# Attention block with adaptive norm and routed experts: a change to the order of loads, the first batch's halves, the engine of two norms, and the last batch's tail

## The chip, the cores and the metric

One core of one Trainium2 chip. TensorE multiplies, VectorE (DVE), ScalarE (ACT) and GpSimd (POOL) do the rest, SyncE (SP) issues every DMA. Each engine runs its own program in order and meets the others at semaphores. The metric is the device time in microseconds of one execution. Times below count from the first instruction of the profiled execution.

## What is computed

```python
x = L0_attn_x                                   # (4, 512, 128) f32
mod = (silu(c) @ wmod).reshape(4, 6, 1, 128)    # sa, ca, ga, sb, cb, gb
ga = (2 * (ga >= 0) - 1) * maximum(abs(ga), 0.25)      # the same for gb
h = layernorm(x) * (1 + ca) + sa
x = x + ga * attention(h)      # 16 heads of 8, causal, bias -|i-j| * slope, then Wo
h = layernorm(x) * (1 + cb) + sb
e = argmax(h @ gate_w.T)       # one of 8 experts
x = x + gb * (h + h @ expert_w[e].T)
```

## The kernel before

There are 4 batches of 512 tokens (four tiles of 128) and 16 heads, worked in 8 pairs, so 32 pairs in all. The program of every engine is the same list of places `(g, k)`: `g` is a step, `k` one of three places in it. At step `g` TensorE makes the scores of pair `g` once to find each row's maximum (pass a: `score_a`, `a_bank`, three PSUM banks, read by VectorE in `pass_a_max`, L1006) and, four steps later (`LAG = 4`), once more transposed with the bias, the mask and the maximum as extra rows (pass b: `score_b`, `b_bank`, two banks), so that ScalarE can take the exponential straight from PSUM (`exps`, L837). GpSimd zeroes the half above the diagonal (L492). The product with the values runs per two pairs (`values`, L695), into `v_bank`.

Queries and keys are each split into three bfloat16 parts, whose products give the f32 score. The parts of a batch are stored to DRAM and fetched back in the rows that the scores want (`store_parts`, `fetch_parts`, on SyncE, at the places in `STORE` and `FETCH`). For batch 0 there is no time for this: the first two pairs (`EARLY = 2`) are placed by TensorE with a matrix of ones and zeros (`place_sb`, L727) and copied by ScalarE and VectorE.

The side work of a batch (norm, query, key, value, maxima, attention output, output product, second norm, gate, experts) hangs at places of the steps, by hand, in `SIDE`, `SIDE_LAST`, `ONEHOT`, `CHOSEN`, `FEED`, `MASK_DVE`, `MASK_POOL`, `N1_*` and `N2_*`. A `task` uses the one PSUM bank `side`: TensorE fills it (`fill` waits until the task before has been read), ScalarE or VectorE empties it. A norm is: statistics (`begin_stats`, L901), aggregates and a first root from bits (`begin_root`), three Newton steps of four operations on GpSimd (`newton_steps`, L462 to L465), four subtract-and-multiply operations on VectorE (`end_norm`, L948), and four transposes on TensorE. The first and the last norm do their Newton steps on VectorE, in nine dependent operations (L933 to L936).

The start is a chain: x, the product of `silu(c)` with all six parts of `wmod` (L711, twelve passes), fills that keep TensorE busy (`keep_clock`, L604), norm of batch 0, transposes (L530), hT (L792), query and key product, the split on VectorE (L1045 to L1049), placement. The statistics and root of batch 1 come on VectorE at place (0, 0), its norm at (1, 0); the gates are made on VectorE ahead of the split and turned into rows at (1, 0).

The second norm of the last batch, the last gate and the last attention output are tasks like the others (`SIDE_LAST`), each over 512 columns. The experts of batches 0 to 2 go through masked inputs (`feed_expert`, L541, eight per batch, into `e_bank`); those of the last batch come as eight full products (L778), from which VectorE picks by predicate (L1121). The eight feeds of batch 2 lie between and behind the last value products (`FEED_LAST`).

Of the kernel before, what the change touches and what calls it, by code (L numbers as in the profile page):

```python
# [31 lines left out]
def adaln_block(nc, x, wqT, wkT, wvT, woT, gwT, ewT, cT, wmod, qrows, krows, place, ident, identb, causal,  # L32
# [21 lines left out]
    EARLY = 2  # L54
# [8 lines left out]
    FILL_START, FILL_NORM, FILL_AFTER, FILL_PLACE, FILL_TASK = 10, 4, {"norm1": 3, "key": 2}, 2, 1  # L63
    FILL_BACK = 2
# [13 lines left out]
    SIDE = {(0, 0): [("norm2", 2)], (0, 2): [("gate", 2)], (1, 2): [("norm1", -1)], (2, 0): [("expert_back", 3)],  # L78
# [3 lines left out]
    SIDE_LAST = {(8 * B, 0): [("norm2", B - 2)], (8 * B, 2): [("gate", B - 2)], (8 * B + 2, 0): [("expert_back", B - 3)],  # L82
                 (8 * B + 2, 2): [("ew_rows", 0)], (8 * B + 5, 2): [("attn", B - 1)],
                 (8 * B + 6, 1): [("outproj", B - 1)], (8 * B + 8, 0): [("norm2", B - 1)],
                 (8 * B + 8, 1): [("gate", B - 1)]}

    ONEHOT, CHOSEN = (1, 0), (1, 2)
# [14 lines left out]
    LAST = 8 * B + 9  # L102
# [6 lines left out]
    BACK_LAST = (8 * B + 8, 0)  # L109

# [5 lines left out]
    def batch_at(place, g, k, ahead, last=B):  # L116

        b = g // 8 + ahead
        return b if (g % 8, k) == place and g >= 0 and 0 <= b < last else None

    def masks(g, k, pool):

        b = g // 8 - 2
        if not 0 <= b < B - 1:
            return []
        if b == B - 2:
            return [] if pool else [(b, e) for e in MASK_LAST.get((g % 8, k), [])]
        return [(b, e) for e in (MASK_POOL if pool else MASK_DVE).get((g % 8, k), [])]

    def feed(g, k, early=0):  # L130

        g, k = divmod(3 * g + k + early, 3)
        b = g // 8 - 2
        e = (FEED_LAST if b == B - 2 else FEED).get((g % 8, k))
        return (b, e) if e is not None and 0 <= b < B - 1 else None

    def tasks(g, k):

        found = []
        if g < 0:  # L140
            return [(name, 0) for name in ("norm1", "query", "key", "value")] if k == 0 else []
        if (g - LAG) % 2 == 1 and k == 1 and 0 <= (g - LAG - 3) // 2 < NP // 2:
            found.append(("heads_back", (g - LAG - 3) // 2))
# [12 lines left out]
    BY_DVE = {"ew_rows", "heads_back", "outproj", "gate", "expert_back"}  # L156
# [17 lines left out]
    NORMS = [("norm1", 0)]  # L174
    for g in range(LAST):
        for k in range(3):
            if batch_at(N1_ROOT, g, k, 1) is not None:
                NORMS.append(("norm1", g // 8 + 1))
            if batch_at(N2_ROOT, g, k, -1, B - 1) is not None:
                NORMS.append(("norm2", g // 8 - 1))  # L180
    NORMS.append(("norm2", B - 1))

    ctx = ExitStack()
    with ctx:
# [32 lines left out]
        rstd = sb("rstd", [128, TT])  # L217
        newton = sb("newton", [128, TT])
# [59 lines left out]
        loaded_place = sem("loaded_place")  # L278
# [5 lines left out]
        loaded_attn = sem("loaded_attn")  # L284
# [40 lines left out]
        onehot_ready = sem("onehot_ready")  # L325
        onehot_turned = sem("onehot_turned")
# [11 lines left out]
        LOADED_ATTN, LOADED_W = 16 * 3, 16 * 4  # L338
# [110 lines left out]
        def _(pool):  # L449
# [8 lines left out]
            def newton_steps(n):  # L458

                pool.wait_ge(rsqrt_begun, n)  # L460
                for step in range(3):
# [4 lines left out]
                    if step < 2:  # L466
                        link(last)
# [733 lines left out]
```

## Time and profile before

| | |
|---|---|
| median of 2 runs | 238.72 us (237.06 to 240.38) |
| the profiled execution | 239.55 us, of which its span 237.8 us |
| mean granted TensorE clock | 0.932 of full speed |
| busy in the span | TensorE 83%, VectorE 79%, ScalarE 57%, GpSimd 37% |
| DMA | 20.98 MB, 88 GB/s over the span |

The profile is of one execution. Busy shares are means over stages with different limits, so stretches are read one by one. A row of the timeline gives the start, the time, the engine, the line and the operation; "x4" means that so many were put together, and the time is that of all.

### The profile page before, as it was taken

The page shows a single profiled execution, that of the slowest core. Times are in us where ns is not written, and L with a number is a line of the kernel's source. Part 1 is how long each engine was busy: PE and PEld are TensorE (multiplying, and loading weights), DVE is VectorE, ACT ScalarE, POOL GpSimd, SP SyncE. Part 2 cuts the span into 40 slices and gives each one's busy share as a digit, 9 for nine tenths or more (in the row PEclk, how much of TensorE's full clock was granted, in tenths as well). Part 3 has the DMA queues.
Part 4 walks back from the last instruction along what each step waited for, and adds up shares of the span by engine and source line. Part 5 has one row for each costly group of instructions (what it writes and reads, how often), then busy time and mean ns, then how long its engine had stood idle before and what let it go on. Part 6 is the DMA issues. An engine that isn't in the chain of part 4 may idle for free.

```text
span 237.8 us, 6204 instructions
## 1 busy us (share of the span) xinstructions
PE 198.0 (83%) x2090; PEld 109.2 (46%) x2093; DVE 186.8 (79%) x794; ACT 135.5 (57%) x271; POOL 87.8 (37%) x174
## 2 busy tenths in 40 slices
PE   6965997889767878779689999888899978979793
PEld 2633222545334355446344554465445535535393
DVE  3678879667996877999979969989998981375675
ACT  8144126636658786748686656786765757841200
POOL 0002118622442892266239924622523472210000
PEclk9799589555999999979999999999999999999998
DMA  5969973866000276700403964006000000510011
GB/s 155 181 204 266 213 130 132 132 182 90 4 1 6 80 164 160 138 0 4 178 6 135 216 131 57 1 6 223 3 4 0 4 1 4 199 28 0 0 47 44
DMA packets 16656, 20.98 MB, mean 88 GB/s; under 512 B 1881, under 2 KB 13553, under 8 KB 16113
## 3 DMA queue, kind: packets, MB, share of 16 engines
q1 hardware_dynamic: 16624, 20.59, 36.0%
q8 instruction: 17, 0.28, 0.5%
q14 instruction: 15, 0.11, 0.2%
HBM read 13.08 MB, written 7.36 MB: 86 GB/s over the span
## 4 chain that ended last, share of the span: by engine, by line
PE 47%; DVE 21%; issue 11%; ACT 10%; DMA 5%; SPq 2%; POOL 1%; DVEq 0%
PE v_bank L695 10%; DVE scored L1006 9%; PE e_bank L541 7%; PE b_bank L656 7%; PE side L530 6%; ACT probs L837 6%; PE a_bank L646 3%; DVE normed L948 3%; DMA q_stack<-maxT 2%; PE side L589 2%; PE side L566 2%; PE side L594 2%; DMA wmod_sb<-wmod 2%; DVE maxima L1006 1%; DVE stats L901 1%
## 5 line engine op out<-in xcount | busy, mean ns | idle before, releaser
L1006 DVE CUSTOM_DVE_ANT_0 scored<-a_bank,causal_sb 128x512 bf16<-128x512 f32 (+3 forms) x256 | 111.8, 486 | 20.3 <-PE a_bank L646 19.5
L837 ACT ACTIVATE probs<-b_bank 128x512 f32<-128x512 f32 x178 | 84.8, 522 | 32.0 <-PE b_bank L656 30.5
L656 PE MATMUL b_bank<-q_stack,k_stack 63*128 63x128 bf16 (+2 forms) x414 | 56.4, 253 | 17.9 <-ACT probs L837 8.9
L492 POOL TENSOR_SCALAR_AFFINE_SELECT probs<-probs 128x512 f32<-128x512 f32 x64 | 40.3, 654 | 64.8 <-ACT probs L837 64.8
L646 PE MATMUL a_bank<-k_stack,q_stack 54*128 54x128 bf16 (+3 forms) x256 | 60.5, 324 | 3.8 <-DVE maxima L1006 2.5
L656 PEld LDWEIGHTS b_bank<-q_stack,k_stack 63*128 63x128 bf16 (+1 forms) x414 | 26.0, 97 | 53.3 <-ACT probs L837 34.3
L695 PE MATMUL v_bank<-probs,v_aug 128*32 128x128 f32 (+2 forms) x896 | 47.4, 339 | 0.5 <-ACT probs L837 0.5
L695 PEld LDWEIGHTS v_bank<-probs,v_aug 128*32 128x32 f32 x896 | 23.8, 113 | 19.0 <-issue 12.5
L541 PE MATMUL e_bank<-masked,ew_sb 128*128 128x512 f32 x48 | 25.0, 617 | 0.0
L646 PEld LDWEIGHTS a_bank<-k_stack,q_stack 54*128 54x128 bf16 x256 | 18.9, 96 | 11.6 <-DVE maxima L1006 5.8
L1006 DVE DVE_READ_ACCUMULATOR2_ANT maxima<- 128x1 f32 x256 | 21.1, 82 | 0.0
L1074 DVE TENSOR_TENSOR masked<-h2T,chosen 128x512 f32<-128x512 f32 x18 | 14.3, 824 | 0.0
L462 POOL TENSOR_TENSOR newton<-rstd 128x4 f32<-128x4 f32 x18 | 3.6, 198 | 28.3 <-DVE rstd L923 27.3
L474 POOL TENSOR_TENSOR parts<-proj,parts 128x512 bf16<-128x512 f32 x6 | 6.9, 1156 | 18.0 <-ACT parts L806 18.0
L818 ACT ACTIVATE maxT<-side 8x512 bf16<-8x512 bf16 x16 | 9.3, 582 | 6.4 <-PE side L530 6.0
L530 PE MATMUL side<-ident_sb,headsT 128*128 128x128 f32 x64 | 10.4, 286 | 3.0 <-ACT headsT L869 2.5
L869 ACT ACTIVATE headsT<-v_bank 128x512 f32<-128x512 f32 x16 | 9.6, 602 | 4.3 <-PE v_bank L695 4.3
L530 PEld LDWEIGHTS side<-ident_sb,headsT 128*128 128x128 f32 x64 | 6.9, 144 | 7.0 <-issue 6.1
L792 ACT ACTIVATE hT<-side,mod_sb 128x512 f32<-128x512 f32 x4 | 3.1, 777 | 11.8 <-PE side L530 11.8
L530 PE MATMUL side<-ident_sb,normed 128*128 128x128 f32 x32 | 6.2, 326 | 4.2 <-DVE normed L948 4.2
L541 PEld LDWEIGHTS e_bank<-masked,ew_sb 128*128 128x128 f32 x48 | 7.5, 189 | 3.6 <-issue 2.7
L804 ACT ACTIVATE proj<-side 128x512 f32<-128x512 f32 x6 | 3.6, 597 | 9.2 <-PE side L568 6.4
(130 smaller groups left out, 248.0 us busy)
## 6 DMA issues: line engine op xcount, KB each, us to landing
parts_scratch<-parts SPq DMA_DIRECT2D x8, 384.0 KB, 2.5
chosen<-onehot_scratch SPq DMA_DIRECT2D x3, 1024.0 KB, 4.6
q_stack<-parts_scratch SPq DMA_DIRECT2D x6, 384.0 KB, 5.8
k_stack<-parts_scratch SPq DMA_DIRECT2D x6, 384.0 KB, 5.6
parts_scratch<-parts SPq DMA_DIRECT2D x8, 256.0 KB, 2.8
parts_scratch<-parts SPq DMA_DIRECT2D x8, 128.0 KB, 2.8
q_stack<-maxT SPq DMA_DIRECT2D x64, 2.0 KB
out<-result SPq DMA_DIRECT2D x3, 256.0 KB, 3.7
```

The source lines that it names most:

```text
L492: nc.gpsimd.affine_select(out=diag, in_=diag, compare_op=ALU.is_ge, fill=0.0, base=0, pattern=[[0, TT], [1, 128]], channel_multiplier=-1)\
L530: last = nc.tensor.transpose(dst[:, 128 * t:128 * t + 128], src(t), idn)
L541: nc.tensor.matmul(e_bank[:, :], ew_sb[:, e, :], masked[:, e, :], start=(e == 0), stop=(e == E - 1)).then_inc(experts_fed, 1)
L646: return nc.tensor.matmul(a_bank[(6 * g + 2 * k + h) % AB][:, at:at + keys], q_stack[b % 2][lo:lo + R_MAX, q0:q0 + 128], k_stack[b % 2][lo ...
L656: return nc.tensor.matmul(bank_of_b(6 * g + 2 * k + h)[:, at:at + cols], k_stack[b % 2][lo:hi, k0:k0 + 128], q_stack[b % 2][lo:hi, q0:q0 + ...
L695: last = nc.tensor.matmul(v_bank[32 * c:32 * c + 32, 128 * qt:128 * qt + cols], v_aug[:, b % 2, kt, 4 * quad + c, :], probs[:, u % 2, c, a ...
L818: ins = nc.scalar.activation(maxT[:, n % 2, :], side[0:8, 0:256].bitcast(bf16), ACT.Copy)
L837: nc.scalar.activation(probs[:, u % 2, 2 * (g % 2) + par, P_AT[k]:P_AT[k] + WIDTH[k]], bank_of_b(n)[:, 0:WIDTH[k]], ACT.Exp).then_inc(b_em ...
L869: nc.scalar.activation(headsT[:, :], v_bank[:, :], ACT.Copy).then_inc(v_emptied, 1)
L948: last = nc.vector.tensor_scalar(normed[:, t, :], src[:, t, :], meanvar[:, t, 0:1], rstd[:, t:t + 1], ALU.subtract, ALU.mult)
L1006: last = nc.vector.tensor_tensor_reduce(out=scored[:, n % 4, at:at + keys], in0=a_bank[n % AB][:, at:at + keys], in1=causal_sb[:, T - keys:T],
L1074: nc.vector.tensor_tensor(masked[:, e, :], h2T[:, b % 2, :], chosen[:, e, :], ALU.mult)\
```

## The change

Start. The loads are issued in another order, two of them in two parts; the norm of batch 0 signals each tile; hT, query and key are made in halves of 256 tokens, the second half's transposes in `a_bank[1]`; only the first two parts of `wmod` are multiplied ahead of the norm. Two Newton steps on VectorE give way to one step of higher order (7 operations, not 9). ScalarE takes the middle part of query and key. Batch 1's statistics and root come ahead of the split, with Newton on GpSimd. The value product of batch 0 moves behind place (0, 1), the other four parts of `wmod` to (1, 0), the gates to GpSimd, their rows to (2, 2). No fills stand behind norm and first key but seven behind key.

Steps. The norms in between are done by ScalarE, in two halves at the two places of `N1_END` and `N2_END`, with `x * rstd + shift`; GpSimd makes `shift`, so it has 14 operations in place of 12. ScalarE's part of norm1 and key comes later by some places (`LATER`). The gate moves from `side` to `e_bank`. One mask per batch goes from VectorE to GpSimd. The fetch of the query parts follows the maxima; store and fetch of the key parts are later. Feeds are grouped anew.

Tail. From the last value product on, everything is written out by hand, in halves of two tiles; all eight feeds of batch 2 stand between its pieces. The last expert's product is cut in two.

```diff
-    FILL_START, FILL_NORM, FILL_AFTER, FILL_PLACE, FILL_TASK = 10, 4, {"norm1": 3, "key": 2}, 2, 1
+    FILL_START, FILL_NORM, FILL_AFTER, FILL_PLACE, FILL_TASK = 10, 4, {"key": 7}, 2, 1
...
-    FEED = {(4, 0): 0, (4, 1): 1, (4, 2): 2, (5, 1): 3, (5, 2): 4, (6, 2): 5, (7, 0): 6, (7, 1): 7}
-    MASK_DVE = {(3, 0): [0], (3, 2): [2], (4, 0): [3], (4, 2): [4], (5, 0): [5]}
-    MASK_POOL = {(3, 0): [1], (5, 0): [6], (6, 0): [7]}
+    GATE, ONEHOT, CHOSEN = (0, 2), (1, 0), (1, 2)
+    LATER = {"norm1": (2, 0), "key": (4, 0)}
+    FEED = {(4, 0): [0], (4, 2): [1, 2], (5, 1): [3], (6, 2): [4, 5], (7, 0): [6], (7, 1): [7]}
+    MASK_DVE = {(3, 0): [0], (3, 2): [2], (4, 0): [3], (4, 2): [4]}
+    MASK_POOL = {(3, 0): [1], (5, 0): [5, 6], (6, 0): [7]}
...
-    N1_STATS, N1_ROOT, N1_END = (7, 0), (0, 0), (1, 0)
-    N2_STATS, N2_ROOT, N2_END = (6, 1), (6, 2), (7, 2)
-    STORE, FETCH = {(3, 2): 0, (4, 2): 1}, {(4, 0): 0, (5, 0): 1}
+    N1_STATS, N1_ROOT, N1_END = (7, 0), (0, 0), [(1, 0), (1, 1)]
+    N2_STATS, N2_ROOT, N2_END = (6, 1), (6, 2), [(7, 1), (7, 2)]
+    STORE, FETCH = {(3, 2): 0, (5, 0): 1}, {(4, 2): 0, (6, 0): 1}
...
+            sp.dma_start(wmod_sb[:, 0:2 * D], wmod[:, 0:2 * D]).then_inc(loaded_mod, 16)
             sp.dma_start(ident_sb[:, :], ident).then_inc(loaded_ident, 16)
-            sp.dma_start(wmod_sb[:, :], wmod).then_inc(loaded_mod, 16)
-            for dst, src in ((wq_sb[:, :], wqT), (wk_sb[:, :], wkT), (wv_sb[:, :], wvT)):
-                sp.dma_start(dst, src).then_inc(loaded_attn, 16)
-            sp.dma_start(place_sb[:, :, :, :, :], place).then_inc(loaded_place, 16)
+            sp.dma_start(wq_sb[:, :], wqT).then_inc(loaded_wq, 16)
+            sp.dma_start(wk_sb[:, :], wkT).then_inc(loaded_wk, 16)
+            sp.dma_start(x_sb[:, 1, :, :], x[1].rearrange("(t p) d -> p t d", p=128)).then_inc(loaded_x1, 16)
+            sp.dma_start(place_sb[:, 0, :, :, :], place[:, 0, :, :, :]).then_inc(loaded_place[0], 16)
...
             sp.dma_start(causal_sb[:, :], causal).then_inc(loaded_causal, 16)
+            sp.dma_start(place_sb[:, 1, :, :, :], place[:, 1, :, :, :]).then_inc(loaded_place[1], 16)
+            sp.dma_start(wv_sb[:, :], wvT).then_inc(loaded_wv, 16)
+            sp.dma_start(wmod_sb[:, 2 * D:6 * D], wmod[:, 2 * D:6 * D]).then_inc(loaded_mod_rest, 16)
             sp.dma_start(identb_sb[:, :], identb).then_inc(loaded_identb, 16)
-            sp.dma_start(x_sb[:, 1, :, :], x[1].rearrange("(t p) d -> p t d", p=128)).then_inc(loaded_x1, 16)
...
+            def normalise(n, src, half):
+                act.wait_ge(rstd_ready, n)
+                act.wait_ge(side_filled, USE[NORMS[n - 1]] + 1)
+                for t in (2 * half, 2 * half + 1):
+                    last = nc.scalar.activation(normed[:, t, :], src[:, t, :], ACT.Identity, bias=shift[:, t:t + 1],
+                                                scale=rstd[:, t:t + 1])
+                if half:
+                    last.then_inc(norm_done, 1)
...
+            dve.wait_ge(loaded_x1, 16)
+            begin_stats(x_sb[:, 1, :, :])
+            begin_root(1)
             for s, name in ((0, "query"), (1, "key")):
                 dve.wait_ge(side_by_act, by_act(name, 0))
...
+            for s in range(2):
+                dve.wait_ge(first_split, s + 1)
+                nc.vector.tensor_tensor(parts[:, s, 0 if s else 2, :], rest[:, s, :], parts[:, s, 1, :], ALU.subtract)\
+                    .then_inc(parts_done[s], 1)
...
+            feed_expert(FEED_HEADS, B - 2)
+            dve, act = emptied(len(USES))
+            pe.wait_ge(side_by_dve, dve)
+            pe.wait_ge(side_by_act, act)
+            pe.wait_ge(b_emptied, 6 * NP)
+            for half in range(2):
+                pe.wait_ge(last_heads, half + 1)
+                half_turned(HEADS_BANKS, lambda t: headsT[:, 128 * t:128 * t + 128], half, last_heads_turned)
+            feed_expert(FEED_DIVIDE, B - 2)
+            for half in range(2):
+                pe.wait_ge(last_attn, half + 1)
+                half_turned(ATTN_BANKS, lambda t: attn[:, t, :], half, last_attn_turned)
+            feed_expert(FEED_ATTN, B - 2)
...
+            for e in FEED_NORM:
+                feed_expert(e, B - 2)
...
+            act.wait_ge(experts_fed, E * (B - 1))
+            nc.scalar.activation(backT[:, :], e_bank[:, :], ACT.Copy, scale=gates[:, 1, B - 2:B - 1]).then_inc(e_emptied, 1)
...
```

## Rows read from the trace of the kernel before

**Rows 1.** Timeline up to the first scores: start us, us, engine, line, operation, tile.

```profile
6.12 1.60 PE L711 MATMUL e_bank<-c_silu,wmod_sb 128*128 128x4 f32 x12 [1.26 <-DMA wmod_sb<-wmod]
...
7.35 0.16 DVE L936 SCALAR_TENSOR_TENSOR rstd<-newton,rstd 128x4 f32<-128x4 f32 x1
...
7.55 1.11 DVE L948 TENSOR_SCALAR normed<-x_sb,meanvar,rstd 128x128 f32<-128x128 f32 x4
...
9.24 1.06 PE L530 MATMUL side<-ident_sb,normed 128*128 128x128 f32 x4
...
12.35 0.60 ACT L806 ACTIVATE parts<-side 128x512 bf16<-128x512 f32 x1 [1.23 <-PE side L566]
...
12.98 0.69 DVE L1045 SCALAR_TENSOR_TENSOR rest<-side,parts 128x512 f32<-128x512 f32 x1 [2.68 <-ACT parts L806]
...
15.96 0.69 DVE L1049 TENSOR_TENSOR parts<-rest,parts 128x512 bf16<-128x512 f32 x1
...
18.77 0.69 DVE L1006 CUSTOM_DVE_ANT_0 scored<-a_bank,causal_sb 128x512 bf16<-128x512 f32 x1 [0.51 <-PE a_bank L646]
...
20.00 0.87 DVE L901 BATCH_NORM_STATS2 stats<-x_sb 128x6 f32<-128x128 f32 x4
```

**Rows 2.** Page, part 2: granted TensorE clock in 40 slices.

```profile
PEclk9799589555999999979999999999999999999998
```

**Rows 3.** Windows, one per step or run of steps; columns as in the first line.

```profile
core 0: us, PE busy (x) PEld busy (x) DVE busy (x) ACT busy (x) POOL busy (x), PEclk, DMA share, GB/s
18.77:38.63 19.86, 16.85 (x80) 6.22 (x80) 17.40 (x83) 5.59 (x10) 5.79 (x15) 0.83 0.83 164
42.82:61.03 18.21, 16.50 (x158) 8.98 (x155) 12.47 (x58) 10.32 (x22) 5.75 (x11) 0.57 0.69 132
65.35:72.22 6.87, 4.80 (x75) 2.79 (x71) 6.21 (x25) 4.16 (x9) 2.92 (x9) 1.00 0.00 1
72.22:87.42 15.20, 11.69 (x154) 5.82 (x154) 11.91 (x52) 11.71 (x26) 10.42 (x13) 1.00 0.27 79
99.53:105.67 6.14, 4.69 (x50) 2.26 (x42) 6.00 (x29) 2.84 (x7) 3.53 (x14) 0.78 0.11 14
111.24:116.75 5.51, 4.44 (x62) 2.39 (x52) 5.21 (x25) 3.46 (x8) 1.22 (x2) 1.00 0.34 118
...
189.43:194.31 4.88, 4.85 (x52) 2.02 (x44) 4.39 (x22) 2.95 (x8) 3.54 (x14) 1.00 0.00 1
```

**Rows 4.** Timeline of the tail.

```profile
210.94 1.12 PE L541 MATMUL e_bank<-masked,ew_sb 128*128 128x512 f32 x2
...
211.99 1.51 PE L695 MATMUL v_bank<-probs,v_aug 128*32 128x256 f32 x40
...
218.11 4.46 PE L541 MATMUL e_bank<-masked,ew_sb 128*128 128x512 f32 x10
...
226.48 2.92 PE L778 MATMUL a_bank<-ew_gated,h2T 128*128 128x128 f32 x24
...
234.67 0.76 DVE L1125 TENSOR_TENSOR final<-picked,x 128x256 f32<-128x256 f32 x2
```

**Rows 5.** Groups by line and form, ScalarE: busy us, mean ns.

```profile
L837 ACT ACTIVATE probs<-b_bank 128x256 f32<-128x256 f32 x60 | 20.5, 372 | 9.5 <-PE b_bank L656 9.1
...
L792 ACT ACTIVATE hT<-side,mod_sb 128x512 f32<-128x512 f32 x4 | 3.1, 777 | 11.8 <-PE side L530 11.8
```

**Rows 6.** Chain of waits, 40 to 50 us.

```profile
44.65 4.87 DMA q_stack<-maxT
```

**Rows 7.** Timeline, VectorE, step 9.

```profile
66.64 2.04 DVE L948 TENSOR_SCALAR normed<-x_sb,meanvar,rstd 128x128 f32<-128x128 f32 x4
```

**Rows 8.** Timeline, ScalarE and GpSimd, step 15.

```profile
100.22 1.17 ACT L837 ACTIVATE probs<-b_bank 128x512 f32<-128x512 f32 x2
...
102.73 0.20 POOL L465 TENSOR_TENSOR rstd<-rstd,newton 128x4 f32<-128x4 f32 x1
```

**Rows 9.** Page, part 6: DMA issues, median us to landing.

```profile
x_sb<-x SPq DMA_DIRECT2D x2, 256.0 KB, 5.4
```

More of the change, by code:

```diff
@@ L114, in value_step, with batch_at @@
         return (u, late // 2) if 0 <= u < NP // 2 and late % 2 == 0 else None
-    def batch_at(place, g, k, ahead, last=B):
+    def batch_at(place, g, k, ahead, last=B, first=0):
         b = g // 8 + ahead
-        return b if (g % 8, k) == place and g >= 0 and 0 <= b < last else None
+        return b if (g % 8, k) == place and g >= 0 and first <= b < last else None
     def masks(g, k, pool):
@@ L140, in tasks @@
         if g < 0:
-            return [(name, 0) for name in ("norm1", "query", "key", "value")] if k == 0 else []
-        if (g - LAG) % 2 == 1 and k == 1 and 0 <= (g - LAG - 3) // 2 < NP // 2:
+            return [(name, 0) for name in ("norm1", "query", "key")] if k == 0 else []
+        if (g, k) == (0, 1):
+            found.append(("value", 0))
+        if (g - LAG) % 2 == 1 and k == 1 and 0 <= (g - LAG - 3) // 2 < NP // 2 - 1:
             found.append(("heads_back", (g - LAG - 3) // 2))
@@ L171, in by_act @@
         return emptied(USE[name, n] + 1)[1]
[L174 to L181, printed above, removed]
+    NORMS = [("norm1", 0), ("norm1", 1)] + [root_at(g, k) for g in range(LAST) for k in range(3) if root_at(g, k)] \
+        + [("norm2", B - 1)]
     ctx = ExitStack()
@@ L531, in turned, with gate @@
                 return last
+            def gate(bank, n):
+                for t in range(TT):
+                    last = nc.tensor.matmul(bank[:, E * t:E * t + E], h2T[:, n % 2, 128 * t:128 * t + 128],
+                                            gw_sb[:, :], start=True, stop=True)
+                return last
             def feed_expert(e, b):
@@ L544, in task @@
             def task(name, n):
-                if (name, n) != ("key", 0):
+                if (name, n) not in (("query", 0), ("key", 0)):
                     fill((name, n))
-                if (name, n) == ("gate", 0):
-                    pe.wait_ge(loaded_w, LOADED_W)
                 if (name, n) == ("maxima", 0):
@@ L590, in task @@
                                                 wo_gated[:, n, :], start=True, stop=True)
-                if name == "gate":
-                    pe.wait_ge(side_by_act, by_act("norm2", n))
-                    for t in range(TT):
-                        last = nc.tensor.matmul(side[:, E * t:E * t + E], h2T[:, n % 2, 128 * t:128 * t + 128],
-                                                gw_sb[:, :], start=True, stop=True)
                 if name == "expert_back":
@@ new lines, in _ @@
+            feed_expert(FEED_ATTN, B - 2)
+            for half in range(2):
+                pe.wait_ge(last_attnT, half + 1)
+                for t in (2 * half, 2 * half + 1):
+                    at = 128 * (t - 2 * half)
+                    last = nc.tensor.matmul(OUT_BANKS[half][:, at:at + 128], attnT[:, 128 * t:128 * t + 128],
+                                            wo_gated[:, B - 1, :], start=True, stop=True)
+                last.then_inc(last_out, 1)
+            for e in FEED_NORM:
+                feed_expert(e, B - 2)
@@ new lines, in _ @@
+            for half in range(2):
+                pe.wait_ge(last_normed, half + 1)
+                half_turned(ATTN_BANKS, lambda t: normed[:, t, :], half, last_normed_turned)
+            pe.wait_ge(e_emptied, B - 1)
+            turned(v_bank, lambda t: backT[:, 128 * t:128 * t + 128], ident_sb[:, :]).then_inc(back_filled, 1)
+            for half in range(2):
+                pe.wait_ge(last_h2T, half + 1)
+                for t in (2 * half, 2 * half + 1):
+                    last = nc.tensor.matmul(side[:, E * t:E * t + E], h2T[:, (B - 1) % 2, 128 * t:128 * t + 128],
+                                            gw_sb[:, :], start=True, stop=True)
@@ L779, in _ @@
+            last.then_inc(last_gate, 1)
+            for n, (e, first, end, bank) in enumerate(PIECES):
+                if bank is v_bank:
+                    pe.wait_ge(back_added, 1)
+                if bank is side:
+                    pe.wait_ge(onehot_ready, B)
+                if n == E:
+                    pe.wait_ge(selected, 1)
+                for t in range(first, end):
+                    last = nc.tensor.matmul(bank[:, 128 * t:128 * t + 128],
                                             h2T[:, (B - 1) % 2, 128 * t:128 * t + 128], ew_gated[:, e, :],
@@ L875, in _ @@
                         .then_inc(e_emptied, 1)
+                before = feeds(g, k)
                 if batch_at(ONEHOT, g, k, -2, B - 1) is not None:
@@ new lines, in _ @@
+            for half in range(2):
+                mine = slice(2 * half, 2 * half + 2)
+                dve.wait_ge(last_out, half + 1)
+                link(nc.vector.tensor_tensor(x1[:, b % 2, mine, :],
+                                             OUT_BANKS[half][:, 0:256].rearrange("p (t d) -> p t d", t=2),
+                                             x_sb[:, b, mine, :], ALU.add))
+                begin_stats(x1[:, b % 2, :, :], range(2 * half, 2 * half + 2))
+            begin_root(norms)
```

377 lines of the change are left out of this document (233 added, 144 removed).

## Prediction

> **What bounds the kernel now.** I read the page first, then the clock line, the timeline of the first 20 us, a table of the steps (a step is one value of `g`: the score pass of one head pair beside the second pass of the pair four steps earlier), and the timeline of the last 26 us. Three stages have three limits.
>
> - Ramp, 0 to 18.77 us: one chain, with nothing to hide behind. Weight product, norm, transposes, hT, query, three-part split, placement, first scores [rows 1]. TensorE is at its lower level, 1.2 GHz, for part of it, as the digit 5 in the clock line shows [rows 2].
> - Steps, 18.77 to about 213.5 us: VectorE and TensorE take turns as the limit. VectorE is busy for 6.21 of 6.87 us in step 9, 6.00 of 6.14 in step 15, 5.21 of 5.51 in step 17; TensorE for 4.85 of 4.88 in step 31 [rows 3]. ScalarE has 1.9 to 3.3 us left in each of these (2.0 in step 23, which repeats step 15).
> - Tail, from the end of the last value products (211.99 + 1.51 = 213.50): again one chain, 24.3 us long [rows 4].
>
> **Ramp, up to the first score.** Each term is a shift against the rows before [rows 1].
> 1. Newton on VectorE becomes 3 + 4 dependent steps where 9 stood; they follow each other in 0.2 us (the last starts at 7.35, the norm at 7.55), so the norm starts 0.4 earlier, at 7.15.
> 2. The transposes start now at 9.24, though the norm's four tiles end at 8.66, as the fills that keep the clock up stand behind 12 weight products (6.12 to 7.72). Only 4 of these 12 stay ahead; at their 0.13 each they are done near 6.4, and the fills by 7.5 to 8.2. The tiles are signalled one by one, so the transposes run from 7.5 to about 8.7, against 10.30: -1.6.
> 3. hT in halves: the first half needs only two tiles. A 256-column ScalarE copy is 0.37 us against 0.60 for 512, and hT's form with two per-partition operands is 0.78 for 512 [rows 5], so a half is about 0.55. Query can begin near 8.8 and end near 10.3 (now just before the copy at 12.35), as the first query half runs beside the second half of hT; the key product follows to about 11.6.
> 4. Split: now VectorE does three dependent instructions for each of the two, from 12.98 to 16.65. With the middle cast on ScalarE (0.6) VectorE keeps two of 0.69 for each. Query part 10.3 to 10.9, remainder to 11.6; key part 11.6 to 12.2, remainder to 12.9; ScalarE's cast of it to 13.55, last subtraction to 14.25. Now that end is 16.65: -2.4.
> 5. From there to the first score is 2.1 us now (16.65 to 18.77) and stays so. I take -2.3. The bounds: -0.6, if only the Newton step and the fill slack count and TensorE stays low longer; -3.3, if query and key run at the higher level throughout.
>
> The loads: the same bytes in another order, two issues more. All the first loads together must land in any order by the time at which they do now, and batch 1's rows of x are issued before the placement matrix. I cost this at nothing, with a rival below.
>
> **Ramp, steps 0 to 3** (19.86 us now, VectorE busy 17.40, clock 0.83 [rows 3]). Batch 1's statistics (from 20.00, 0.9) and root (four aggregates and three dependent steps, 1.0) stand between the first and second group of scores [rows 1]; they move to where VectorE waits for the query: -1.9. Its norm (1.1, as at 7.55) goes to ScalarE, idle there (5.59 of 19.86 busy): -1.1. Against this the value product (8 passes, 1.1) comes into step 0 and the later weight products (8 x 0.13) into step 1; they stand in front of scores on TensorE: +1.0 to +2.1; I take 1.4, since the fills can give way. Sum -1.6; bounds 0 and -3. So step 4 starts 3.9 us earlier.
>
> **Steps 4 to 8.** SyncE now issues batch 1's query fetch before the second set of maxima, and waits for the store first; that DMA lands at 49.52, and in the chain of waits TensorE's second pass of step 6 stands right behind it [rows 6]. The change fetches after the maxima. What is late next is TensorE's value product, done 0.5 earlier: -0.5. Bounds 0 and -3: the clock is 0.57 in steps 5 to 7, 18.21 us, against 15.20 for steps 10 to 12 at full clock [rows 3]; with the DMA wait gone a full clock would show.
>
> **Norms to ScalarE** (steps 9, 15, 17, 23, 31). Each takes four instructions off VectorE: 2.04 us in step 9 [rows 7], about 1.1 elsewhere. ScalarE gets four ACTIVATEs of 128 columns; no row has this form. Nearest: 0.37 for 256 columns; the two per-partition operands add 0.18 (0.78 against 0.60) [rows 1, 5]; by the slope, 0.26 + 0.18 = 0.44 each, 0.9 per half. From both sides: 0.19 and 0.55.
> - Step 9: VectorE falls to 4.2, and the first copy hT no longer stands before the exponentials; ScalarE has 4.16 + 1.8 of 6.87. -1.2.
> - Step 17: the same with 3.46 + 1.8 of 5.51: -0.6.
> - Steps 15, 23, 31: here ScalarE waits for GpSimd. In step 15 its exponentials of the middle place end at 101.39, the last Newton step at 102.93; two more 0.28 us steps make it 103.5 [rows 8]. So 2.1 us of waiting, 1.3 in the other two by the same rows there. Queued behind it are the exponentials of the last place, and behind those TensorE's next banks. VectorE's relief pays most of it: I take +0.4 each, +1.2; bounds -1.5 and +3.4.
> - One mask from VectorE to GpSimd: its step is full on TensorE, -0.3 (0 to -0.8).
>
> The Trainium skill, "SBUF — State Buffer", section on who interferes with whom, says that some VectorE instructions and GpSimd lock each other out of a shared port while ScalarE waits for nobody. Step 9's 2.04 against 1.11, with GpSimd at work beside it, agrees; by that rule the whole 2.04 would come back there, and the sum would be 0.8 lower.
>
> **Tail.** The first expert feed (210.94, 1.1 us) stands before the last value products now [rows 4]; it moves behind them: -1.1. From their end: feed 0.9, then halves: head transposes to 1.5, division to 2.2 beside feed 1, attention transposes to 3.0, output product to 4.9, statistics to 6.1 (now 6.4), root 2.4 (now 2.8). But the last five feeds (4.46 us, one stretch [rows 4]) end only at 9.2, and the backT copy (0.7) stands before h2T on ScalarE; the gate ends at 11.6, and the experts begin there, not at 13.0: -1.4. At the end the last mask and add are done in halves: 0.85 after TensorE's last product, now about 1.5 (a mask of 0.7 and two adds, 0.76 [rows 4]): -0.7. Sum -3.2; bounds -1 and -5.
>
> **Sum.** -2.3 -1.6 -0.5 -1.2 -0.6 +1.2 -0.3 -3.2 = -8.5 on the profiled execution's 239.55 (span 237.8 and 1.7 around it): 231.05. The median of the two runs, 238.72, lies 0.83 below that execution; so 230.2.
>
> **The rivals.**
> 1. The clock. TensorE was at its lower level for some 32 us (twice 1 - 0.932 of the span), three slices of 5.9 of them in a row from 41.6 on [rows 2], behind step 4, where the second pass sets in. The price is 18.21 - 15.20 = 3.0 us for that stretch. Gone: 227.2. Another such stretch, as the fills after the norm are fewer: 233.2. For: the change moves TensorE's idle times. Against: step 4 itself stays as it is. 12% each.
> 2. VectorE, in order, waits for batch 1's x before it can take the first query remainder. This load takes 5.4 us to land now [rows 9]; issued near 3.7 it lands at 9.1, and statistics and root (1.9) end at 11.0: just in time. If it lands two us later, the first score comes 2 us later: 232.2, or 233.5 with step 4 also held. 14%.
> 3. ScalarE takes VectorE's place as the limit. Waits 2.1 + 1.3 + 1.3 + 0.1 and 20 x 0.44 = 13.6 us, against 11.9 of idle ScalarE in the five steps [rows 3]. If all is passed on and the relief of VectorE is worth nothing, -3.9 -0.5 -3.2 + 13.6 = +6: 244.7, slower. It decides from the point where more than 7.6 us are passed on. For: GpSimd's end lies behind ScalarE's arrival in three steps. Against: the gaps. 4%. The Trainium skill, "ScalarE: Activation LUTs", rules for kernel authors, says to do add and multiply on VectorE and to budget about 0.3 us plus 0.83 ns per element; by that 20 x 0.41 = 8.1 us (an estimate from that page) stand where I have 8.8. No row here has the instruction.
> 4. The tail saves nothing but its last halves, as the feeds fill it: 232.7. 6%.
>
> **How the numbers follow.** The forecast has 52%. The limit between faster and same is 2%, about what a measurement of this kernel can tell: 233.9. Above it lie rival 3, half of rival 2's upper end, and sums of the weak bounds: 18%, of which 4% slower. The range takes the forecast's terms at their bounds in part (-4.5, +4) and rivals 1, 2 and 4: 225.0 to 235.5.
>
> **What would show it.** Right: first score near 16.4, step 4 near 34.7; VectorE without norms from step 1 on; ScalarE idle before its first normalise in step 15 for about 2 us; the maxima's DMA landing before TensorE asks; first expert product of the tail 11 to 12 us after the last value product. Wrong: the query remainder waiting for a load, ScalarE near 95% in steps 15 and 23, a second long stretch at 0.5 in the clock line.

## The result, and the profile after

| | before | changed |
|---|---|---|
| median | 240.69 us (10 runs) | 235.91 us (11 runs) |
| ratio, 95% interval | | 0.9865 [0.9815, 0.9914] |
| the profiled execution read below | 239.55 us, span 237.8, clock 0.932 | 237.00 us, span 235.3, clock 0.949 |

The change is worth 1.35% by the ratio, where I forecast 3.6% (230.2 against 238.72), and the median lies just above a range that ends at 235.5. Some executions of a kernel are some per cent longer than its others: the ratios leave these out and the medians do not, and the first profile of the changed kernel (238.79 us; the rows here are those of a second one, taken beside the experiments) and the profiles of experiments 2, 3, 5, 6 and 8 were taken in such executions.

The forecast was the sum -8.5 on the profiled execution; here it is -2.55. I cut both executions at the starts of steps (VectorE's first read of a step's scores) and set the stages beside the terms. Steps past 31 have no such read; step 35 is cut at the exponential that ScalarE starts at 207.3 (before) and 206.3 (changed). Differences are taken before rounding. The last column is experiment 4, told further down.

| stage | before, us | changed, us | difference | forecast | changed, SyncE's places as before |
|---|---|---|---|---|---|
| to the first score | 18.8 | 16.8 | -1.9 | -2.3 | 15.6 |
| steps 0 to 3 | 19.9 | 18.3 | -1.6 | -1.6 | 18.0 |
| **steps 4 to 8** | 26.7 | 29.0 | **+2.3** | **-0.5** | 25.2 |
| step 9 | 6.9 | 6.5 | -0.4 | -1.2 | 6.0 |
| steps 10 to 14 | 27.3 | 27.1 | -0.2 | 0 | 27.1 |
| **steps 15 and 16** | 11.7 | 13.3 | **+1.6** | +0.4 | 11.9 |
| step 17 | 5.5 | 5.5 | 0 | -0.6 | 5.5 |
| steps 18 to 34 | 90.6 | 89.7 | -0.8 | +0.5 | 89.7 |
| step 35 to the end | 30.5 | 28.9 | -1.6 | -3.2 | 29.0 |

**Ramp.** Timeline of the changed kernel up to the first score (start, us, engine, line, operation, tile), against [rows 1]:

```profile
6.90 1.87 PE L654 MATMUL v_bank<-idle_sb 128*128 128x512 bf16 x4
...
7.26 1.11 DVE L1109 TENSOR_SCALAR normed<-x_sb,meanvar,rstd 128x128 f32<-128x128 f32 x4
8.41 0.87 DVE L1057 BATCH_NORM_STATS2 stats<-x_sb 128x6 f32<-128x128 f32 x4
8.56 0.63 PE L598 MATMUL side<-ident_sb,normed 128*128 128x128 f32 x2
...
11.77 0.69 DVE L1201 SCALAR_TENSOR_TENSOR rest<-side,parts 128x512 f32<-128x512 f32 x1 [1.47 <-ACT parts L914]
...
16.84 0.69 DVE L1173 CUSTOM_DVE_ANT_0 scored<-a_bank,causal_sb 128x512 bf16<-128x512 f32 x1 [0.51 <-PE a_bank L696]
```

It is the chain of before, shorter link by link: the transposes begin at 8.56 instead of 9.24, the first query remainder at 11.77 instead of 12.98, and batch 1's statistics stand right behind the norm, so its x [rows 9] kept nobody waiting. The first four fills take 1.87 us here and 1.02 us in experiment 4, though the granted clock reads 1.00 from 6 to 9 us in both; what makes the difference is not shown.

**The loss.** The changed kernel's chain of waits around step 8 (start, us, what), of which [rows 6] shows the counterpart two steps earlier, at step 6 of the kernel before:

```profile
42.98 7.75 DMA parts_scratch<-parts
...
50.75 0.32 SPq L412
...
51.63 0.59 SPq L461
...
53.48 4.63 DMA q_stack<-maxT
...
58.15 0.28 PE b_bank L706
```

Nothing in it is arithmetic. The key parts' store takes until 50.73, only then does SyncE issue the key fetch (L412), behind it the maxima (L461), and TensorE begins step 8 at the moment when the last of these small DMAs has landed. The same stands at step 16. In the list of waits (us in total, times, longest):

```profile
PE b_bank L706 <- DMA q_stack<-maxT: 6.7, 3, 3.3
...
ACT normed L943 <- POOL shift L494: 3.8, 3, 2.1
```

The second line is the wait that I had priced (2.1, 1.3 and 1.3, so 4.7 in all). Waits like the first I had announced as gone; 3.3 us of it stand at step 8, 2.3 at step 16 and 1.1 at step 4.

**Windows** of the changed kernel, for [rows 3]; the clock column (PEclk, 1.00 is 2.4 GHz) shows what follows the wait:

```profile
core 0: us, PE busy (x) PEld busy (x) DVE busy (x) ACT busy (x) POOL busy (x), PEclk, DMA share, GB/s
...
50.50:58.90 8.40, 4.34 (x70) 2.63 (x66) 5.06 (x24) 3.37 (x8) 1.65 (x3) 0.93 0.56 96
58.90:64.10 5.20, 4.49 (x45) 2.21 (x43) 4.36 (x23) 3.26 (x8) 3.33 (x13) 0.50 0.01 3
...
104.90:111.00 6.10, 6.10 (x77) 3.84 (x78) 5.19 (x28) 4.41 (x10) 3.98 (x16) 0.72 0.01 3
111.00:116.60 5.60, 4.51 (x62) 2.40 (x54) 4.43 (x22) 4.56 (x12) 1.25 (x3) 1.00 0.34 110
```

In step 7 (50.5 to 58.9) TensorE is busy for 4.34 of 8.40 us. After it, in step 8, the granted clock is 0.50, that is 1.2 GHz, and the step takes 5.20 us; at full clock it takes 4.40 (experiment 4).

**Tail** of the changed kernel, against [rows 4]:

```profile
208.18 4.29 POOL L543 TENSOR_TENSOR masked<-h2T,chosen 128x512 f32<-128x512 f32 x3
...
208.93 2.38 PE L745 MATMUL v_bank<-probs,v_aug 128*32 128x384 f32 x56
209.21 5.02 DVE L1226 TENSOR_TENSOR masked<-h2T,chosen 128x512 f32<-128x512 f32 x5
...
214.15 0.20 DVE L1255 RECIPROCAL inv_sum<-side 128x8 f32<-128x8 f32 x1
...
223.93 2.92 PE L875 MATMUL a_bank<-ew_gated,h2T 128*128 128x128 f32 x24
...
231.30 0.44 DVE L1285 COPY_PREDICATED picked<-choice,side 128x256 f32<-128x256 int32 x1
...
232.58 0.42 DVE L1291 TENSOR_TENSOR final<-picked,x 128x256 f32<-128x256 f32 x1
```

The value products end at 211.31. VectorE, which should divide the last heads then, is still at five masks: they take 1.0 us each, the first of them beside GpSimd's three, where eight with GpSimd idle took 0.61 each in the kernel before (4.89 us from 210.20). So the first reciprocal starts 2.84 us after the values, and the experts start 12.62 us after them (12.98 before, 11.6 forecast). At the end, VectorE comes to the last halves at 231.30, 0.6 us after TensorE began its last piece, and needs four operations for them: the last add ends 1.7 us after that, against 1.5 us for the three operations of before.

### The profile page after: what moved, and what is told of

Its sections match the earlier page's. It is cut to its first block, busy times and chain, and to the rows that moved or that the text cites. A ratio compares the mean times of both kernels' runs of the same rounds, so it can differ in the third digit from the quotient of the medians.

```text
span 237.1 us, 6229 instructions
## 1 busy us (share of the span) xinstructions
PE 201.2 (85%) x2095; PEld 112.5 (47%) x2097; DVE 175.9 (74%) x751; ACT 144.0 (61%) x305; POOL 97.0 (41%) x196
## 4 chain that ended last, share of the span: by engine, by line
PE 39%; ACT 15%; DVE 14%; DMA 13%; issue 9%; SPq 5%; POOL 2%; DVEq 0%; ACTq 0%
PE v_bank L745 9%; ACT probs L956 8%; PE b_bank L706 7%; DMA parts_scratch<-parts 6%; DMA q_stack<-maxT 6%; PE side L566 4%; DVE scored L1173 4%; SPq L461 3%; PE e_bank L583 3%; PE a_bank L696 2%; DVE masked L1226 2%; PE side L623 2%; PE e_bank L571 2%; ACT normed L943 2%; PE side L626 1%
## 5 line engine op out<-in xcount | busy, mean ns | idle before, releaser
L706 PE MATMUL b_bank<-q_stack,k_stack 63*128 63x128 bf16 (+2 forms) x414 | 58.8, 261 | 19.3 <-ACT probs L956 7.7
L528 POOL TENSOR_SCALAR_AFFINE_SELECT probs<-probs 128x512 f32<-128x512 f32 x64 | 39.2, 638 | 64.0 <-ACT probs L956 64.0
L696 PE MATMUL a_bank<-k_stack,q_stack 54*128 54x512 bf16 (+3 forms) x256 | 62.0, 328 | 1.4 <-ACT k_stack L978 0.8
L706 PEld LDWEIGHTS b_bank<-q_stack,k_stack 63*128 63x128 bf16 (+1 forms) x414 | 26.7, 99 | 54.0 <-ACT probs L956 30.7
L745 PE MATMUL v_bank<-probs,v_aug 128*32 128x128 f32 (+2 forms) x896 | 48.6, 347 | 0.5 <-ACT probs L956 0.5
L583 PE MATMUL e_bank<-masked,ew_sb 128*128 128x512 f32 x48 | 24.2, 612 | 0.0
L500 POOL TENSOR_TENSOR parts<-proj,parts 128x512 bf16<-128x512 f32 x6 | 7.0, 1161 | 19.9 <-ACT parts L914 19.9
L543 POOL TENSOR_TENSOR masked<-h2T,chosen 128x512 f32<-128x512 f32 x11 | 14.4, 1328 | 0.0
L1226 DVE TENSOR_TENSOR masked<-h2T,chosen 128x512 f32<-128x512 f32 x13 | 11.5, 908 | 0.0
L654 PE MATMUL v_bank<-idle_sb 128*128 128x512 bf16 x21 | 7.1, 498 | 1.1 <-POOL idle_sb L504 1.1
L488 POOL TENSOR_SCALAR minus_mean<-meanvar 128x4 f32<-128x4 f32 x6 | 1.3, 223 | 15.5 <-DVE rstd L1079 15.5
L943 ACT ACTIVATE normed<-x,shift,rstd 128x128 f32<-128x128 f32 x12 | 5.3, 488 | 3.7 <-POOL shift L494 3.7
```

Of the source, the lines that this page charges most:

```text
L528: nc.gpsimd.affine_select(out=diag, in_=diag, compare_op=ALU.is_ge, fill=0.0, base=0, pattern=[[0, TT], [1, 128]], channel_multiplier=-1)\
L543: nc.gpsimd.tensor_tensor(masked[:, e, :], h2T[:, b % 2, :], chosen[:, e, :], ALU.mult)\
L583: nc.tensor.matmul(e_bank[:, :], ew_sb[:, e, :], masked[:, e, :], start=(e == 0), stop=(e == E - 1)).then_inc(experts_fed, 1)
L696: return nc.tensor.matmul(a_bank[(6 * g + 2 * k + h) % AB][:, at:at + keys], q_stack[b % 2][lo:lo + R_MAX, q0:q0 + 128], k_stack[b % 2][lo ...
L706: return nc.tensor.matmul(bank_of_b(6 * g + 2 * k + h)[:, at:at + cols], k_stack[b % 2][lo:hi, k0:k0 + 128], q_stack[b % 2][lo:hi, q0:q0 + ...
L745: last = nc.tensor.matmul(v_bank[32 * c:32 * c + 32, 128 * qt:128 * qt + cols], v_aug[:, b % 2, kt, 4 * quad + c, :], probs[:, u % 2, c, a ...
```

## The experiments

All edits are to the changed kernel unless it says otherwise. "Before" is run beside each of them.

**1. The changed kernel again.** No edit.

> The changed kernel once more, beside the three that edit it. All theories: 0.985 to 0.99 of the kernel before. Theory 1 (SyncE's order: the key fetch stands ahead of the maxima's DMAs): TensorE waits for the maxima 3 to 4 us at the start of step 8 and 1.5 to 2.5 us at the start of step 16, again in this execution. Theory 3 (only the clock, at random): the long stretch at the lower level from 104.4 to 118.1 us stands elsewhere or is gone in this execution.

Measured: 236.10 us, 0.9896 [0.9845, 0.9947]. Its profile is the one read above. The waits of the first profile (3.4 us at step 8, 2.0 at step 16) are there again (3.3 and 2.3); the stretch at the lower clock behind step 15 shrank to step 16 (0.72 in the window above). So the waits belong to the kernel, and the long stretch belonged to the first execution.

**2. The key's store ahead of the query's fetch.**

```diff
-    STORE, FETCH = {(3, 2): 0, (5, 0): 1}, {(4, 2): 0, (6, 0): 1}
+    STORE, FETCH = {(3, 2): 0, (4, 2): 1}, {(4, 2): 0, (6, 0): 1}
```

> The key's store goes in front of the query's fetch, so that it lands earlier and the key fetch (and the maxima behind it) isn't held up. Theory 1: TensorE's waits for the maxima at steps 8 and 16 fall from 5.9 us in all to under 1; the key fetch is issued near 44 instead of 49.4; time 3.4 + 2.0 us less than the changed kernel, and up to 2 more if the stretch at the lower clock level behind step 15 goes with them: 0.965 to 0.977 of the kernel before. Theory 2 (ScalarE's norms eat the gain): no change to the changed kernel, 0.983 to 0.99. Theory 3 (clock at random): waits gone, but the time within 1.5 us of the changed kernel.

Measured: 234.07 us, 0.974 [0.9666, 0.9814]. SyncE's timeline:

```profile
39.92 1.39 SPq L396 DMA_DIRECT2D parts_scratch<-parts  x3
41.35 1.22 SPq L412 DMA_DIRECT2D q_stack<-parts_scratch  x2
43.70 0.82 SPq L412 DMA_DIRECT2D k_stack<-parts_scratch  x2
48.61 13.84 SPq L461 DMA_DIRECT2D q_stack<-maxT  x6
```

The key fetch is issued at 43.7, as expected, and the maxima at 48.61 with nothing of SyncE's in their way. Yet TensorE still waits 2.78 us for them at step 8, until 56.56. The time fell into the range expected (0.965 to 0.977), and the wait at step 16 to 0.8 us, but the waits at the two steps were expected under 1 us in all and measured 3.6. With that falls my first form of theory 1 (SyncE stands at a wait, so the maxima are issued late). The DMA issues of the two kernels (tile, KB each, median us to landing) show what holds instead, first the changed kernel's, then this one's:

```profile
k_stack<-parts_scratch SPq DMA_DIRECT2D x2, 384.0 KB, 6.0
```

```profile
k_stack<-parts_scratch SPq DMA_DIRECT2D x2, 384.0 KB, 10.0
```

The key fetch is issued 7 us earlier and lands 2.4 us earlier (55.44, not 57.88): for the rest it stands in line behind the query fetch, which lands at 49.49.

**3. The maxima ahead of the key's fetch.** The same line; only what it becomes is shown from here on.

```diff
+    STORE, FETCH = {(3, 2): 0, (5, 0): 1}, {(4, 2): 0, (6, 2): 1}
```

> The key's fetch goes behind the maxima of the same step instead of ahead of them. Theory 1: the maxima's DMAs are issued near 48.3 and TensorE no longer waits for them, but the key fetch is issued near 50.8 and lands some 6 us later, near 57: the first scores of step 8 wait for the key stack instead, so little is gained, 0.978 to 0.99 of the kernel before. If the key's landing had slack of its own: 0.965 to 0.975. Theory 2: 0.983 to 0.99.

Measured: 244.29 us, 0.9953 [0.9878, 1.0027]. The maxima no longer hold TensorE at step 8, but it sits idle for 3.53 us all the same, and starts at 59.87; the two parts of the key fetch were issued at 52.69 and 53.14, and the second landed at 59.67. The key stack takes the place of the maxima, as expected, at a price that is not below the expected one (0.978 to 0.99).

So the second form of theory 1: **the stores and fetches of a batch are one chain on the DMA engines, 15 to 19 us long from the issue of the query fetch until TensorE has the last of what it needs, whatever order SyncE gives them.** 41.02 to 58.11 in the changed kernel, 41.35 to 56.56 in experiment 2 (there the key's store lies ahead of the chain), 40.52 to 59.67 in this one, and below 36.05 to 53.81 in experiment 4 and 44.67 to 61.13 in experiment 5. Step 8 can't begin before the chain ends, and the change starts it late. The changed kernel's SyncE:

```profile
33.90 1.50 SPq L396 DMA_DIRECT2D parts_scratch<-parts  x3
38.55 2.42 SPq L461 DMA_DIRECT2D q_stack<-maxT  x4
41.02 0.91 SPq L412 DMA_DIRECT2D q_stack<-parts_scratch  x2
41.98 1.55 SPq L396 DMA_DIRECT2D parts_scratch<-parts  x3
```

and what the DMA engines do from 37 to 41 us in it (40 slices of 0.1 us):

```profile
DMA  0000000000000000000000000000000000000000
...
DMA packets 8, 0.00 MB, mean 1 GB/s; under 512 B 4, under 2 KB 8, under 8 KB 8
```

The query's store has landed by 37.3, the fetch that may follow it stands in SyncE's program behind the maxima of (4, 1), which come at 38.55, and four small issues of 0.6 us each. For 3.7 us the DMA engines move nothing but these maxima, and for 4.6 at the next batch (83.1 to 87.7). The kernel before lost nothing there:

```profile
38.47 1.34 SPq L369 DMA_DIRECT2D parts_scratch<-parts  x3
41.91 0.84 SPq L385 DMA_DIRECT2D q_stack<-parts_scratch  x2
```

By its chain of waits the store landed at 41.89, and the fetch went out at 41.91.

**4. All of SyncE's places as before.**

```diff
+    STORE, FETCH = {(3, 2): 0, (4, 2): 1}, {(4, 0): 0, (5, 0): 1}
```

> The changed kernel with SyncE's places for store and fetch as before (query fetch at (4, 0), ahead of the maxima of (4, 1); key store at (4, 2); key fetch at (5, 0)). Theory 1 as it stands now: the fetches and stores of a batch are one chain on the DMA engines, each packet behind those issued earlier, and the change starts the query fetch 3.7 and 4.6 us after its store has landed (37.3 to 41.0, 83.1 to 87.7). Put back, the key stack lands near 53 instead of 57.9 and near 98 instead of 104, the maxima right behind; TensorE's waits of 3.3 and 2.3 us at steps 8 and 16 go, a wait for the maxima at step 6 of at most 1 us may come; time 4 to 6 us less than the changed kernel, 0.962 to 0.975 of the kernel before. Theory 2 (ScalarE's norms eat the gain): 0.983 to 0.99. The reason of the change itself (the fetch keeps the maxima of (4, 1) from TensorE): step 6 waits 2 us or more, no gain.

Measured: 229.57 us, 0.9628 [0.9563, 0.9692]. One line back, and the gain is 3.7%, not 1.35%. SyncE, the chain behind it, and two windows:

```profile
36.05 0.84 SPq L412 DMA_DIRECT2D q_stack<-parts_scratch  x2
...
39.49 1.46 SPq L396 DMA_DIRECT2D parts_scratch<-parts  x3
45.23 0.83 SPq L412 DMA_DIRECT2D k_stack<-parts_scratch  x2
```

```profile
49.98 3.83 DMA q_stack<-maxT
53.86 0.23 PE b_bank L706
```

```profile
49.00:54.40 5.40, 4.11 (x69) 2.32 (x66) 5.03 (x25) 3.35 (x8) 1.65 (x3) 1.00 0.47 67
54.40:58.80 4.40, 2.93 (x45) 1.60 (x42) 4.30 (x24) 3.43 (x8) 2.78 (x10) 1.00 0.00 0
```

The chain starts 5 us earlier and ends at 53.81, 4.3 us earlier; the waits for the maxima fall from 6.7 to 1.4 us (0.9 at step 4 and 0.6 at step 8). Step 8 now runs at full clock, 4.40 us against 5.20. The reason of the move itself, that the query fetch keeps the maxima of (4, 1) from TensorE, falls too: it stands ahead of them again, they take 7.1 us from first issue to last landing instead of 3.5, and at step 6 a weight load of TensorE waits 0.4 us for them, a matmul never.

**5. The kernel before with the changed places.** The same line, the other way.

> The kernel before with only the changed places for store and fetch. Theory 1: there the maxima of (4, 1) no longer stand behind the query fetch, but the key stack lands some 2.5 to 4 us later than now (58.3 and 102.0), so that steps 8 and 16, which begin at 61.0 and 105.7, wait a little or not at all: -1 to +1 us, 0.996 to 1.005. My prediction's step (0.5 us gained): 0.998. That the move hurts by itself: 1.005 to 1.015.

Measured: 243.72 us, 1.0169 [1.0105, 1.0233]. I had given it -1 to +1 us; it is slower by 1.7%, more than I had given even to the case that the move hurts by itself (0.5 to 1.5%), though the interval reaches into that. Its chain around step 8:

```profile
46.62 6.72 DMA parts_scratch<-parts
...
56.09 5.04 DMA q_stack<-maxT
...
61.18 0.28 PE b_bank L656
```

The chain runs from 44.67 to 61.13, and TensorE, which had little slack here, waits 4.9 us. The part of the change that was to save 0.5 us costs some 4 on its own.

**6. The query fetch alone put back.**

```diff
+    STORE, FETCH = {(3, 2): 0, (5, 0): 1}, {(4, 0): 0, (6, 0): 1}
```

> The changed kernel with one place of SyncE put back: the query fetch at (4, 0) again, ahead of the maxima of (4, 1); key store and key fetch stay at (5, 0) and (6, 0) as changed. If the late start of the query fetch alone makes the chain late (theory 1): like the kernel with all of SyncE's places as before, 228.5 to 231.5 us, 0.960 to 0.972, no wait for the maxima at steps 8 and 16 above 0.5 us. If the key's later store and fetch also count: between that and the changed kernel, 232 to 235.

Measured: 230.84 us, 0.9599 [0.9537, 0.966], like experiment 4. Of the waits for the maxima 1.3 us are left; the longest, 0.9, stands at step 4, and steps 8 and 16 have 0.2 us and none. The key's two places make no difference that shows; the query fetch's place is the cause.

**7. The norms back on VectorE.** `end_norm`'s four operations for the norms in between stand on VectorE again at (1, 0) and (7, 2), ScalarE's `normalise` and GpSimd's two added operations are gone.

> The changed kernel with the norms in between back on VectorE, in one piece at (1, 0) and (7, 2), and without GpSimd's two added steps. Theory 1: steps 8 and 16 start as late as in the changed kernel, whatever the norms do; ScalarE's waits for GpSimd (3.7 us) pass to VectorE; 0 to 2 us slower than the changed kernel, 0.985 to 1.0 of the kernel before. Theory 2: 2 to 4 us faster than the changed kernel, 0.972 to 0.98.

Measured: 236.02 us, 0.9871 [0.9825, 0.9918]: no difference to the changed kernel. Theory 2 (ScalarE's norms eat the gain) falls. But the wait for the DMA chain hides what happens ahead of it, so the same was done without that wait:

**8. The same with SyncE's places as before and the tail of experiment 10.**

> SyncE's places as before, tail masks three to five, and all norms in between back on VectorE, so that no DMA wait at steps 8 and 16 hides what the norms do. My prediction's terms (-1.1 for batch 1's norm, -1.2 at step 9, -0.6 at step 17, +1.2 at steps 15, 23 and 31): 1.7 us slower than the same kernel with the norms on ScalarE (229.2), near 231, 0.962 to 0.974. Theory 2 (the norms on ScalarE cost more than they give): 1 to 3 us faster, 0.945 to 0.956. From the steps 18 to 32 of the earlier run with the norms on VectorE, those at 23 and 31 cost 1.0 us on ScalarE; the ramp then decides the sign.

Measured: 231.50 us, 0.961 [0.9547, 0.9673], beside 0.9594 [0.9536, 0.9653] with the norms on ScalarE (experiment 11): not told apart by the time, the steps tell more. Steps 1 and 2 take 11.5 us against 8.8 with the norms on ScalarE (11.4 in experiment 7 against 8.4 in the changed kernel), at a granted clock of 0.70 against 1.00; step 17 takes 5.51 against 5.54; in the changed kernel, steps 18 to 34 take 89.7, in experiment 7 88.7. The chain of waits in step 17 says why nothing came there; first the kernel before, then experiment 4:

```profile
112.72 0.85 DVE normed L948 x3
```

```profile
105.10 0.86 ACT normed L943 x2
```

On VectorE the norm was in the chain, on ScalarE it is in the chain again, ahead of the exponentials.

**9. Only the second norms on VectorE.** First norms (steps 1, 9, 17) stay on ScalarE, second norms (steps 7, 15, 23, 31) go back; the rest as in 8.

> As the kernel beside it, but the first norms of a batch (steps 1, 9, 17) on ScalarE and only the second norms (steps 7, 15, 23, 31) on VectorE. If the mechanism of the prediction holds, with gains at 1, 9, 17 and losses at 15, 23, 31: 0.8 to 1.6 us less than the kernel with all norms on ScalarE (229.2), near 228, 0.950 to 0.960, the fastest of all. If the losses at 15, 23 and 31 are given back later anyway: 229 to 230.

Measured: 231.29 us, 0.9532 [0.9462, 0.9603]. Steps 18 to 34 take 88.7 us again, 1.0 less than with ScalarE's second norms. The ratio is the lowest of all and lies in the expected range, but the interval overlaps with that of experiment 11, so that it is the fastest is not shown.

**10. Tail masks three to five.**

```diff
-    MASK_LAST_DVE, MASK_LAST_POOL = {(3, 1): [0, 2], (4, 0): [4, 6, 7]}, {(3, 1): [1, 3], (3, 2): [5]}
+    MASK_LAST_DVE, MASK_LAST_POOL = {(3, 1): [0, 1, 2]}, {(3, 1): [3, 4], (3, 2): [5, 6, 7]}
```

> Tail alone: VectorE keeps three masks of batch 2, GpSimd takes five. Theory 4 (the shared masks hold VectorE until 216.0, past the last heads' transposes at 214.6): the first reciprocal starts 1.2 us earlier against the end of the value products, 1.6 instead of 2.8 us after it; time 1.0 to 1.3 us less than the changed kernel, 0.980 to 0.984 of the kernel before. If the feeds set the tail's end anyway: no change. If five masks on GpSimd are late for the feeds: 0 to 1 us slower.

Measured: 233.80 us, 0.9781 [0.9719, 0.9843].

```profile
206.28 2.38 PE L745 MATMUL v_bank<-probs,v_aug 128*32 128x384 f32 x56
206.56 3.81 DVE L1226 TENSOR_TENSOR masked<-h2T,chosen 128x512 f32<-128x512 f32 x3
...
210.29 0.19 DVE L1255 RECIPROCAL inv_sum<-side 128x8 f32<-128x8 f32 x1
```

The reciprocal starts 1.63 us after the values, as expected, and from step 35 to the end it takes 27.7 us, not 28.9. That is 1.2 of the 2.3 us between the medians. The rest lies ahead of the tail, where the two kernels are the same, and I have no cause for it: in this execution the first score comes at 15.8, TensorE waits 1.2 us, not 3.3, for the maxima at step 8, and that step has the full clock.

**11. Experiments 4 and 10 together.**

> The changed kernel with SyncE's places as before and the tail's masks shared three to five (VectorE, GpSimd). Theories 1 and 4 together: 5 to 7.5 us less than the changed kernel, 0.955 to 0.968 of the kernel before, the sum of the two single runs within a microsecond. If both gains come from the clock alone: no sum.

Measured: 229.24 us, 0.9594 [0.9536, 0.9653]. The tail keeps its 27.7 us, and the experts begin 11.4 us after the values. In the median only 0.3 us are added to experiment 4, within what the runs scatter: the expected sum of the two single gains did not come. It beats both kernels.

## Why the prediction was wrong

**The step that failed is "Steps 4 to 8".** It took -0.5, with bounds 0 and -3, for the fetch that moves behind the maxima, and named TensorE's value product as the next to be late. It measured +2.3, and in steps 15 and 16, where the next batch does the same, +1.6 against +0.4; of the 6.0 us that the forecast missed, 3.9 lie there, 1.6 in the tail, and the rest is made up of smaller misses both ways. The saving was nothing: steps 4 to 6 take 15.36 us in the changed kernel and 15.35 in experiment 4, with the fetch ahead of the maxima again, at the same granted clocks. The loss is 3.0 us in step 7 (8.4 against 5.4) and 0.9 in step 8. I looked at the DMA that the move frees (the maxima of (4, 1)) and not at the one that it delays: the query fetch, behind which the key's store, the key's fetch and the maxima of (6, 1) all stand. The rows were to be had in the kernel before:

```profile
51.31 0.96 SPq L385 DMA_DIRECT2D k_stack<-parts_scratch  x2
54.51 2.41 SPq L432 DMA_DIRECT2D q_stack<-maxT  x4
```

```profile
60.26 0.23 PE L656 MATMUL b_bank<-q_stack,k_stack 63*128 63x128 bf16 x1
```

The key fetch goes out at 51.31, the maxima behind it, the last of them lands at 58.56, and TensorE first reads the new stacks at 60.26. So 1.7 us of slack lay there, and I had let 3.9 us of ramp gain through it. The query fetch goes out 3.3 us after the start of step 4 in the kernel before and 2.4 us after it in experiment 4, so there the chain moves with the ramp; in the changed kernel it goes out 5.9 us after it.

The clock added to it in step 8: 0.50, where experiment 4 has 1.00. In step 16 it added nothing (0.72, and 0.76 in experiment 4). My rival 1 had the price of such a stretch (3.0 us) and no place for it; at step 8 it stands behind this wait, and goes with it. That the clock alone made the difference (theory 3) falls with experiments 4, 5 and 6, which move the time by one line of SyncE.

**Ramp: right in its terms.** -1.9 and -1.6 against -2.3 and -1.6; in experiment 4, whose code is the same up to here, the first score comes at 15.6, 3.2 us earlier than before, near the bound of -3.3. In steps 0 to 3 the granted clock also rose, from 0.83 to 1.00, which the term does not have; how much of the 1.6 us is the clock and how much VectorE's relief is not separated. Rival 2 (x of batch 1 late) did not happen.

**Step 9:** -0.4 at a mean granted clock of 0.70, -0.85 at full clock in experiment 4, against -1.2. The norm is hardly the reason: in experiment 7, with the norm on VectorE and the full clock, the step takes 6.1 us, against 6.0 in experiment 4 and 6.9 before. So VectorE's relief, the mechanism of this term, gave about 0.1 us between these two executions; what gave the rest was not tried. **Step 17:** 0 against -0.6; VectorE's busy time fell from 5.21 to 4.4 us, and the step kept its length, since the norm stands in the chain on either engine. **Steps 23 and 31:** the loss on ScalarE (0.4 each forecast) is shown by the 1.0 us of experiments 7 and 9. Each of the four ACTIVATEs takes 0.49 us, above both figures of the prediction, 0.44 and 0.41. **Steps 18 to 34** gained 0.8 all the same, as steps 21 and 29, where feeds and masks lie, fell by 0.9 each (7.43 to 6.56, 6.41 to 5.55); I had 0.3 for the mask, but which part of the regrouping did it was not tried.

**Tail:** -1.6 against -3.2. The feed gave its share (the values end 5.0 us after step 35 begins, not 6.2). The experts begin only 0.4 earlier, not 1.4: VectorE's masks stood in front of the division, and experiment 10 gets it back. I had given this sharing with GpSimd no price. The Trainium skill, "SBUF — State Buffer", section on who interferes with whom, says that a VectorE instruction with two SBUF inputs contends with a GpSimd instruction that reads SBUF; the masks agree with it, 0.61 us with GpSimd idle and 1.0 to 1.27 beside GpSimd's. The last halves gave nothing (+0.1 against -0.7), as VectorE was the later of the two engines there.

**Rival 3** (ScalarE as the limit) did not come: its waits are 3.8 us in all, and experiment 7 shows no cost in the time.

That experiment 4 ends at 229.57, so near the forecast of 230.2, owes something to chance: there the ramp, steps 4 to 8 and steps 18 to 34 gave 1.1, 1.1 and 1.4 us more than my terms, the tail 1.6 and step 17 0.6 less.

## What to carry to other kernels

When a change makes one stage earlier, follow every transfer that the next stage needs back to its first issue, and ask whether it moves along; a gain passes only as far as the slack of the slowest chain that stays. A fetch that waits for nothing but its store belongs right behind it in the issuing program, and small urgent transfers are cheaper late than a large chain is. An engine relieved inside a chain gains nothing if the work goes to the next engine of the same chain, as in step 17.

## What the runs showed of the hardware

Small DMAs behind a large one landed with the large one: the four DMAs of maxima (2 KB each) took 6.5 us from their first issue to the last landing behind the key's 768 KB (51.63 to 58.11, the key's own last landing at 57.88), and 7.9 us in experiment 2 (48.61 to 56.51), where the key fetch had been issued more than 4 us before them. With no fetch ahead of them four such DMAs took 3.5 us in the changed kernel (38.55 to 42.02). The Trainium skill, "DMA: Bandwidth & Descriptors", section on queues, rings and completion order, says that each DMA engine takes its ring's descriptors in order, though a later one may finish its write first; the landings here agree with the order.

A wait of 3.3 us of TensorE for such a DMA was followed by a step at 1.2 GHz (0.50 from 58.9 to 64.1); without the wait (experiment 4), and after one of 1.2 us (experiment 10), the same step had the full clock (1.00). At step 16 the wait made no such difference: 0.72 after 2.3 us, 0.76 without.
